# The w3 stage: four row tiles take turns on each piece of weights

### What does this kernel compute?

```python
x = layernorm(x + conv(x, filt))              # filter of 2048 taps over the tokens that follow
h = silu(x @ w1.T * s1) * (x @ w2.T * s2)     # 1024 -> 4096
h = gelu(h @ h1.T * t1)                       # 4096 -> 4096
h = gelu(h @ h2.T * t2)                       # 4096 -> 4096
out = layernorm(x + h @ w3.T * s3)            # 4096 -> 1024
```

### Which lines change?

In the first half of columns, row tiles 0 to 3 are computed together: for each of the eight pieces, as it lands, each of the four tiles runs its four matmuls on it. The two matmuls of each tile that need the last rows of the hidden layer (`ic` 15 and 31) follow at the end. The waits for the four banks are taken before the first matmul. Row tiles 4 to 7, and all tiles of the second half, run one after another as before, with `ic` in plain order.

```diff
             n = (p + 1) * 2 * NB - 1
             t.wait_ge(s_gelu, 4 * n)
+            def w3_room(tl, dh):
+                if dh == 1:
+                    t.wait_ge(s_y, p * 16 + tl + 1)
+                elif tl == 0:
+                    t.wait_ge(s_comb, 5 * n)
+                elif tl <= 2:
+                    t.wait_ge(s_copy, 2 * n + tl)
+                else:
+                    t.wait_ge(s_comb, 5 * n + tl - 2)
+            def w3_mm(tl, dh, ic, first, last):
+                va = (V11 if tl < 4 else V12, XT[p] if tl < 4 else V22)
+                a, q = W3CELL[dh * 8 + ic // 4]
+                mm = t.matmul(bank(tl), R[:, va[ic // NB], ic % NB, (tl % 4) * 128:(tl % 4 + 1) * 128],
+                              R[:, a, 4 * q + ic % 4, :], start=first, stop=last)
+                if last:
+                    mm.then_inc(s_pw3, 1)
+            early = [i for i in range(NOG) if i % NB < NB - 1]
+            for tl in range(4):
+                w3_room(tl, 0)
+            for c in range(8):
+                t.wait_ge(s_w3[c], 16 * (p + 1))
+                for tl in range(4):
+                    for ic in early:
+                        if ic // 4 == c:
+                            w3_mm(tl, 0, ic, ic == 0, False)
+            t.wait_ge(s_gelu, 4 * n + 4)
+            for tl in range(4):
+                w3_mm(tl, 0, NB - 1, False, False)
+                w3_mm(tl, 0, NOG - 1, False, True)
             for dh in range(2):
-                for tl in range(NTP):
-                    m = dh * NTP + tl
-                    va = (V11 if tl < 4 else V12, XT[p] if tl < 4 else V22)
-                    if dh == 1:
-                        t.wait_ge(s_y, p * 16 + tl + 1)
-                    elif tl == 0:
-                        t.wait_ge(s_comb, 5 * n)
-                    elif tl <= 2:
-                        t.wait_ge(s_copy, 2 * n + tl)
-                    else:
-                        t.wait_ge(s_comb, 5 * n + tl - 2)
-                    order = [i for i in range(NOG) if i % NB < NB - 1] + [NB - 1, NOG - 1]
-                    for i, ic in enumerate(order):
-                        if m == 0 and i == NOG - 2:
-                            t.wait_ge(s_gelu, 4 * n + 4)
-                        a, q = W3CELL[dh * 8 + ic // 4]
-                        if tl == 0 and (ic % 4 == 0):
-                            t.wait_ge(s_w3[dh * 8 + ic // 4], 16 * (p + 1))
-                        mm = t.matmul(bank(tl), R[:, va[ic // NB], ic % NB, (tl % 4) * 128:(tl % 4 + 1) * 128],
-                                      R[:, a, 4 * q + ic % 4, :], start=i == 0, stop=i == NOG - 1)
-                    mm.then_inc(s_pw3, 1)
+                for tl in range(4 if dh == 0 else 0, NTP):
+                    w3_room(tl, dh)
+                    for ic in range(NOG):
+                        if dh == 1 and tl == 0 and ic % 4 == 0:
+                            t.wait_ge(s_w3[8 + ic // 4], 16 * (p + 1))
+                        w3_mm(tl, dh, ic, ic == 0, ic == NOG - 1)
     def vector_program(v):
```

### Where does the old version spend its time?

One profiled execution on the slowest core, in us unless ns is written; L12 is line 12 of the kernel. 1 busy time (PEld: TensorE's weight loads), 2 busy tenths in 40 slices (PEclk: granted clock), 3 DMA queues, 4 the chain that ended last, 5 costly groups with the idle time before them and its releaser, 6 DMA issues.

```text
span 2628.2 us, 30717 instructions; the slowest of 8 cores (2618.1 to 2628.2 us)
## 1 busy us (share of the span) xinstructions
PE 2579.2 (98%) x11872; PEld 1163.1 (44%) x11872; DVE 1086.4 (41%) x1776; ACT 400.9 (15%) x567; POOL 188.3 (7%) x360
## 2 busy tenths in 40 slices
PE   7999999999999999999999999999999999999988
PEld 3444444444444444444443444444444444444433
DVE  4121113234444456544441433344444574444414
ACT  3111111111111111111110111111111111111100
POOL 0000000000000000000020000000000000000200
PEclk9999999999999999999998999999999999999989
DMA  7232114444555445555569244445555555555681
GB/s 203 56 109 69 52 53 73 80 73 80 89 89 88 87 87 86 87 88 88 89 106 207 80 77 76 78 76 87 88 89 89 88 86 86 87 88 89 100 173 64
DMA packets 82078, 239.17 MB, mean 91 GB/s; under 512 B 23920, under 2 KB 24048, under 8 KB 81936
## 3 DMA queue, kind: packets, MB, share of 16 engines
q0 software_dynamic: 51040, 185.75, 41.7%
q1 hardware_dynamic: 30896, 51.45, 6.6%
HBM read 396.56 MB, written 20.97 MB: 159 GB/s over the span
## 4 chain that ended last, share of the span: by engine, by line
PE 95%; DMA 3%; DVE 1%; ACT 0%; issue 0%; SPq 0%; DVEq 0%; POOL 0%; ACTq 0%; POOLq 0%
PE pp L257 58%; PE pp L216 17%; PE pp L286 8%; PE pp L170 4%; PE pp L172 4%; PE pp L171 4%; DMA R<-w 2%; DMA xstg<-x 1%; DVE xl L308 0%; ACT xh L450 0%; DVE R L393 0%; DVE bst L313 0%; DVE x1f L331 0%; DVE ws L347 0%; DVE ws L346 0%
## 5 line engine op out<-in xcount | busy, mean ns | idle before, releaser
L257 PE MATMUL pp<-R,ws 128*128 128x512 bf16 x5120 | 1150.1, 380 | 6.6 <-DVE ws L347 6.6
L257 PEld LDWEIGHTS pp<-R,ws 128*128 128x128 bf16 x5120 | 501.5, 98 | 613.9 <-issue 12.4
L257 PE MATMUL pp<-R,wq 128*128 128x512 bf16 x2048 | 483.8, 379 | 0.0
L216 PE MATMUL pp<-Rx,wq 128*128 128x512 bf16 x2048 | 442.4, 379 | 0.0
L344 DVE TENSOR_TENSOR ws<-wq 128x512 bf16<-128x512 bf16 x256 | 108.4, 423 | 714.1 <-DMA wq<-h 392.5
L216 PEld LDWEIGHTS pp<-Rx,wq 128*128 128x128 bf16 x2048 | 200.4, 98 | 241.6
L257 PEld LDWEIGHTS pp<-R,wq 128*128 128x128 bf16 x2048 | 200.4, 98 | 241.7
L286 PE MATMUL pp<-R 128*128 128x512 bf16 x1024 | 231.7, 389 | 15.8 <-DMA R<-w 15.8
L566 POOL DMA_DIRECT2D wq<-h x256 | 135.1, 528 | 1427.5 <-PE pp L257 1366.2
L170 PE MATMUL pp<-xh,Fh 128*128 128x512 bf16 x544 | 206.8, 380 | 18.8 <-DVE xl L308 18.8
L472 ACT ACTIVATE R<-tb,scl_sb 128x512 bf16<-128x512 f32 x256 | 177.5, 718 | 229.4 <-DVE tb L375 191.1
(11 more groups left out here) (50 smaller groups left out, 839.9 us busy)
## 6 DMA issues: line engine op xcount, KB each, us to landing
wq<-h POOLq DMA_DIRECT2D x256, 512.0 KB, 6.0
wq<-w POOLq DMA_DIRECT2D x64, 512.0 KB, 6.0
xstg<-x SPq DMA_DIRECT2D x32, 512.0 KB, 5.3
R<-w POOLq DMA_DIRECT2D x32, 512.0 KB, 28.4
x1f<-x1f SPq DMA_DIRECT2D x16, 512.0 KB, 3.6
Rf<-x1f SPq DMA_DIRECT2D x16, 512.0 KB, 24.7
out<-Rf SPq DMA_DIRECT2D x16, 512.0 KB, 2.6
x1b<-x1b SPq DMA_DIRECT2D x16, 256.0 KB, 3.5
```

Of the source, the lines that this page charges most:

```text
L216: mm = t.matmul(pair[:, h * 512:(h + 1) * 512], wq[k % NSLOT][:, o:o + 128], Rx[:, XT[p], ic, h * 512:(h + 1) * 512], start=ic == 0, stop= ...
L257: mm = t.matmul(bank(7 * rr + j), w[:, b * 128:(b + 1) * 128], R[:, a, 4 * q + b, :], start=q == 0 and b == 0, stop=q == 3 and b == 3)
```

### How long did it take before?

| what | value |
|---|---|
| time, median of 3 runs | 2628.68 us (2627.13 to 3060.59) |
| the profiled execution's own time | 2629.73 us |
| span of its slowest core | 2628.2 us |
| TensorE matmul busy | 2579.2 us, 98% of the span |
| VectorE busy | 1086.4 us, 41% |
| chain of waits, by engine | PE 95%, DMA 3%, VectorE 1% |
| chain of waits, w3 stage | matmuls of line 286 8%, loads of its weights 2% |
| line 286 matmuls | 1024, busy 231.7 us; idle before them 15.8 us, ended by the weights' loads |

### What did the forecast say?

TensorE was taken to bound the kernel. 9.9 + 3.1 us in the first pass and 11.1 + 2.6 us in the second make 26.6 us, less at most about 0.6 us for bank 0: 2603 us, range 2599 to 2611.

### What happened to the run time?

The edit saved 0.9% of the run time.

| what | before | after |
|---|---|---|
| time, median of 5 runs | 2628.68 us | 2604.49 us |
| ratio, after to before | | 0.991, 95% interval 0.9888 to 0.9933 |
| the profiled execution's own time | 2629.73 us | 2604.32 us |
| span of its slowest core | 2628.2 us | 2602.8 us |
| TensorE busy | 2579.2 us, 98% | 2571.5 us, 99% |

Two of the five runs of either kernel (3060.59 and 2957.96 us before, 2727.34 and 2647.13 us after) were slow, with a lower clock on a whole die: every ratio here compares the other runs alone (here three of each, on average 2627.4 and 2603.8 us), while a median is over all runs.

The account below looks back on a forecast made before the run.

Parts of the forecast that it names:

- The waits: Opening of each w3 stage: 9.9 us (first pass) and 11.1 us (second) lost before the eighth piece of weights.
- The clock: Burst behind the eighth piece of each w3 stage: the lowered clock loses 3.1 us, then 2.6 us in the second pass.
- No new wait at the opening: w3 opening: 16 matmuls a piece, 3.4 us, outlast the 3 us to the next; the first three pieces cover 10 us.
- The second half of columns: Second half's start in w3: bank 0 awaits VectorE, held by the s3b load; at most about 0.6 us, in first pass.
- the way in which the gain would have been handed back: w3 second half: pieces land later, TensorE arrives 13 us sooner and waits at a lowered clock, ending near 2630 us.
- The total: Whole kernel: 2603 us, range 2599 to 2611, with chance 0.96 for within 2%.

Follow-up runs that it names:

- run 512: Not a follow-up run: "run" is a verb here; in the changed kernel each of the two w3 stages runs 512 matmuls, in 110.50 and 110.77 us.

### Why was the prediction right?

The main cause: at the opening of each w3 stage TensorE had only four matmuls, 0.86 us, for each piece of weights, and a piece landed about every 3 us. With four row tiles in turn there is always work at hand, so the two stages run 512 matmuls each without a gap, in 110.50 and 110.77 us instead of 123.18 and 124.19: 26.1 us less. With the turns alone undone, and all else of the rewrite kept, the kernel took 2629.49 us, 1.0001 of the kernel before.

- The waits. The prediction put 9.9 + 11.1 = 21.0 us on the time lost before the eighth piece: 15.65 and 16.84 us spent on 27 matmuls worth 5.8 us. What is left of the measured 26.1 us without the clock's 5.25 us, measured apart as told below, is 20.8 us. The step held, and it scales as it should: with two tiles in turn 54 matmuls were done when the eighth piece came, and the stages lost 8.1 us, which is what the same sum gives with the 15.50 and 15.93 us that the eighth piece took in that run (9.2 us with those of the kernel before).
- The clock. The prediction allowed 3.1 + 2.6 = 5.7 us for the half-speed matmuls behind the eighth piece alone. With eight throw-away matmuls behind each of pieces four to seven, which kept the granted clock at 1.00 and did none of the stage's work, that stretch became 5.25 us shorter over the two passes, and the whole kernel 5.0 us (interval 1.8 to 8.4). The profile pages before and after would suggest 10.4 us (231.7 against 221.3 us busy in w3); of the other 5 us about 3.5 are slow matmuls that ran while the next piece was still on its way, so that running them faster only lengthened the wait, and about 1.6 are the ends of the ten bursts before the eighth pieces: the last matmul of a burst counts 0.379 us where one that is followed at once adds 0.216. Here is one of the slow bursts; at a granted clock of 1.00 four matmuls took 1.02 us:

```profile
1383.15 1.86 PE L286 MATMUL pp<-R 128*128 128x512 bf16 x4 [1.43 <-DMA R<-w]
```

- No new wait at the opening. Sixteen matmuls a piece, 3.4 us, were to outlast the 3 us between pieces. The trace after has no wait there. Three tiles did as well (2605.26 us), though twelve matmuls are only 2.6 us: the three pieces that are there at the start give 36 matmuls, 7.8 us, in hand. So four is more than is needed.
- The second half of columns. The prediction feared at most 0.6 us for bank 0, which VectorE can empty only once the column scales have landed. No wait came: the bank was free 0.7 and 0.6 us before it was asked for. Two things differ from the prediction's sum. Its 0.214 us a matmul, read from a count in a window, was a little short; the unbroken stage gives 0.216, and the second half begins 0.5 us later. And in the first pass VectorE's first multiply came 53.87 us after the start of the stage, where it had been 54.69. Nor did the weights of the second half come late, the way in which the gain would have been handed back.
- The total. 2603 us was predicted, from 26.6 us of waits and clock less the 0.6 us allowed for bank 0, and 2604.49 measured. The waits and the clock gave 26.1 us in the w3 stages. The rows were those of core 1, the slowest of the profiled execution and one of the two with the longest w3 waits (15.8 us; the others 12.2 to 14.5). The mean span of the eight cores fell from 2623.3 to 2600.2 us, by 23.1 us; the slowest core's by 25.4, though another core was then the slowest; the median time by 24.2. A sum taken from the core that suffers most so leans a little high for the others; what else is in the last 2 us was not tried.

What the granted clock cost is the place where the Trainium skill is read with care. In "TensorE: Matmul & The Clock Gate", section "HAM oscillation — how this bites in real kernels", the cost of a lowered clock is the throttled time times the share of clock lost. By that formula the mean granted clock, 0.993 before and 0.997 after, would give an estimate of 0.004 x 2628 = 10.5 us, give or take 2.6 us for the rounding of the two means; the run with throw-away matmuls shows 5.25, and the measurement decides.

### What carries over to other kernels?

When the operands of a stage land piece by piece, compare the work that one piece allows with the time to the next, and let as many independent accumulators take turns on it as cover that time; count the pieces already at hand, which can stand in for one of them. Sum the loss from the start of the stage to the last awaited piece at full-clock matmul time, and add only the slow matmuls that come after it. Before trying for more, look at the next gate: here the column scales free the first bank only 0.6 to 0.7 us before it is needed.

### What did the runs show of the hardware?

In the kernel before, bursts of three and four matmuls with waits of 0.9 to 2.9 us between them went with a granted clock that fell to 0.50, the lower of its levels, 1.2 GHz. With two tiles in turn, bursts of eight with waits of 0.8 to 1.5 us left it at 1.00, 2.4 GHz, on the slowest core, which so kept all of the clock's 5.25 us and lost only the waits. That was not so on every core: on core 5 of the same execution waits of up to 1.82 us left the clock at 1.00, but on core 2 it fell, to 0.66 as the mean of 5 us, at a burst that followed a burst of eight and a wait of 2.12 us. So two tiles were close to losing the clock, and the wait and the burst were not varied one at a time.

The cores also drew together. Their spans in the profiled execution were 2618.1 to 2628.2 us before and 2597.7 to 2602.8 us after: the waits for w3 differed from core to core (12.2 to 15.8 us), and they are gone on all eight. How much of the narrower spread is theirs was not measured apart.
